# One more mask per group of five units is written to its score bank by ScalarE, in both attentions

**Profile.** One profiled execution on the slowest core, in us unless ns is written; L12 is line 12 of the kernel. 1 busy time (PEld: TensorE's weight loads), 2 busy tenths in 40 slices (PEclk: granted clock), 3 DMA queues, 4 the chain that ended last, 5 costly groups with the idle time before them and its releaser, 6 DMA issues. The chain is left out here.

```text
span 1545.9 us, 27183 instructions
## 1 busy us (share of the span) xinstructions
PE 1278.8 (83%) x7344; PEld 932.0 (60%) x7345; DVE 1034.8 (67%) x3820; ACT 663.1 (43%) x1221; POOL 472.2 (31%) x519
## 2 busy tenths in 40 slices
PE   4625899997934899999999822499999958999998
PEld 2412455554933788888888711245555538999997
DVE  5646788863468455555555456677788358999996
ACT  0511677774404333233232233067777744444442
POOL 1003234531013345445445400103333312233331
PEclk9865899999558899999999955589999989999999
DMA  6277643410471232332323246844242000000000
GB/s 202 74 154 142 170 103 100 97 37 8 170 266 63 36 53 48 51 51 48 54 48 49 43 132 174 121 98 96 74 104 66 2 1 8 18 18 18 18 18 17
DMA packets 123149, 117.80 MB, mean 76 GB/s; under 512 B 25476, under 2 KB 112428, under 8 KB 123052
## 3 DMA queue, kind: packets, MB, share of 16 engines
q1 hardware_dynamic: 109228, 97.76, 24.8%
q0 software_dynamic: 13824, 18.88, 7.5%
HBM read 78.42 MB, written 37.39 MB: 75 GB/s over the span
## 5 line engine op out<-in xcount | busy, mean ns | idle before, releaser
L925 DVE CUSTOM_DVE_ANT_0 a_S<-a_S,a_raw 128x154 f32<-128x154 f32 x1024 | 292.8, 350 | 113.1 <-PE a_S L693 93.2
L892 ACT ACTIVATE a_E<-a_S 128x512 f32<-128x512 f32 x320 | 189.7, 595 | 76.3 <-PE a_S L732 45.2
L693 PE MATMUL a_S<-a_K,a_QS 96*128 96x154 bf16 x1024 | 146.5, 251 | 88.3 <-DMA a_QS<-query_parts 71.4
L693 PEld LDWEIGHTS a_S<-a_K,a_QS 96*128 96x128 bf16 x1024 | 84.5, 104 | 214.3 <-issue 125.2
L1505 POOL DMA_INDIRECT acc_dram<-e_y,e_row_out x72 | 114.0, 1584 | 165.5 <-DVE e_y L1640 156.3
L925 DVE DVE_READ_ACCUMULATOR2_ANT a_rmax<- 128x1 f32 x1024 | 144.5, 141 | 0.0
L1568 PE MATMUL e_yp<-m_W,e_hidT 128*128 x576 | 136.4, 380 | 0.8 <-ACT e_hidT L1603 0.8
L1549 PE MATMUL e_h<-e_W1high,e_xgT 128*128 x288 | 109.3, 420 | 2.9 <-DVE e_xgT L1626 2.9
L1568 PEld LDWEIGHTS e_yp<-m_W,e_hidT 128*128 128x128 f32 x576 | 103.8, 190 | 12.5 <-issue 1.3
L1549 PE MATMUL e_h<-e_W2high,e_xgT 128*128 x288 | 102.5, 396 | 6.1 <-DVE e_W2low L1620 6.1
L732 PE MATMUL a_S<-a_QS,a_K 99*128 99x512 bf16 x256 | 101.0, 395 | 0.0
(11 more groups left out here) (267 smaller groups left out, 2865.9 us busy)
## 6 DMA issues: line engine op xcount, KB each, us to landing
a_QS<-query_parts SPq DMA_DIRECT2D x288, 64.0 KB, 2.4
query_parts<-q_parts SPq DMA_DIRECT2D x16, 768.0 KB, 3.7
a_QS<-query_parts SPq DMA_DIRECT2D x24, 256.0 KB, 12.0
a_raw<-in_mask SPq DMA_DIRECT2D x16, 308.0 KB, 3.8
X<-in_x SPq DMA_DIRECT2D x4, 1024.0 KB, 11.6
W<-in_w1T SPq DMA_DIRECT2D x8, 512.0 KB, 7.6
xn_dram<-r_xn SPq DMA_DIRECT2D x8, 512.0 KB, 3.0
m_W<-in_w2T SPq DMA_DIRECT2D x8, 512.0 KB
```

The costliest lines, as they stand in the source:

```text
L693: mm = e.matmul(S1[:, v % 2, i * SK:(i + 1) * SK], QS[0:ROWS, k, h, t * P:(t + 1) * P], K[0:ROWS, b % 2, h, :], start=(i == 0), stop=True, ...
L892: e.activation(E[:, g % 2, j + 1, :], S2[:, G % 3, :], ACT.Exp).then_inc(exp_done, 1)
L925: mx = e.tensor_tensor_reduce(s, s, M1[:, k, t, :], 1.0, -3e38, ALU.add, ALU.max, rmax[:, k, t, h:h + 1])
```

**Starting point.**

| what | value |
| --- | --- |
| median of 3 runs | 1544.98 us (1544.86 to 1546.47) |
| profiled execution, own time | 1547.66 us |
| its span | 1545.9 us |
| TensorE busy over the span | 1278.8 us (83%) |
| VectorE busy | 1034.8 us (67%) |
| ScalarE busy | 663.1 us (43%) |
| GpSimd busy | 472.2 us (31%) |
| first attention, about 153 to 375 us: exponentials | 160, 595 ns each |
| the same stretch: masks by bf16 matmul | 128 |
| second attention, about 1005 to 1235 us: masks by fp32r matmul | 192, for 96 units |

**Computes.**

```python
# first attention: 16 heads of 16, context of 154 rows, integer mask
scores = jnp.einsum('bhqd,bhkd->bhqk', Q, K) / jnp.sqrt(jnp.float32(D_K))
scores = jnp.where(mask[:, None, :, :] == 0, NEG_INF, scores)
attn = jax.nn.softmax(scores, axis=-1)
context = jnp.einsum('bhqk,bhkd->bhqd', attn, V)
...
# second attention: float mask, added
scores = jnp.einsum('bhqd,bhkd->bhqk', qh, kh) + encoder_attention_mask
weights = jax.nn.softmax(scores, axis=-1)
ctx = jnp.einsum('bhqk,bhkd->bhqd', weights, vh)
```

**Change tried.** In the first attention `FILLED` takes unit j = 2 in addition to j = -1; in the second it takes j = 0 in addition to j = -1 and 2. For these units ScalarE copies the mask into the bank and TensorE leaves its mask matmul out. In the first attention the copy reads the bf16 mask `M2`, in the second the fp32 mask `raw2`.

```diff
-    FILLED = [u for u, (_, j) in enumerate(UNITS2) if j == -1 or (exact_mask and j == 2)]
+    FILLED = [u for u, (_, j) in enumerate(UNITS2) if j in ((-1, 0, 2) if exact_mask else (-1, 2))]
...
             if UNITS2[u][1] < 0:
                 return M2r[:, n % 2, :]
-            return raw2[:, n % 2, :]
+            return raw2[:, n % 2, :] if exact_mask else M2[:, 0, n % 2, :]
```

**After the run.** The kernel now needs 1.1% less time.

With the change the kernel took 0.9892 of the time before (95% interval 0.9845 to 0.9939), 16.7 us less of 1545.7 us; the median of its executions was 1532.48 us beside 1545.72 us. One of the four executions took 2192.51 us at a mean granted clock of 0.549 and stays out of the ratio; the other three took 1523.57, 1530.48 and 1534.48 us. The predicted 1528 us lies at what the ratio gives (1529 us), and the median in the range.

The account below looks back on a forecast made before the run. TensorE was taken to bound both attentions: 24.3 us of mask matmuls go, a quarter to a third of that is lost to waits, leaving 12.5 and 4.5 us, 17 us in all: 1528 us, between 1519 and 1539.

Parts of the forecast that it names:

- The terms of the sum, 6.7 us and 17.6 us: Mask matmuls leaving TensorE in 32 groups per attention: 32 x 0.21 us in the first, 32 x 0.55 us in the second.
- ScalarE and VectorE stay below the limit, at 87 and 86%: In the attentions, ScalarE rises from 29 to about 32.3 of 37 us, 87%, VectorE to about 86%; neither becomes the limit.
- A quarter to a third of the gain lost to short waits between the score banks, in both attentions: Few score banks between engines bring short waits; about 12.5 us left in the second attention, 4.5 in the first.
- The rival, 1559 us: In the attentions, ScalarE's in-order writes delay exponentials TensorE needs: 38 us added against 24.3 saved; slower had chance 0.08.
- The sum over the rest: Outside the two attentions: the forecast gave no term; its 17 us came from the attentions alone.

**Why the prediction was right, and where a step of it failed.**

The main cause of the outcome: TensorE was without a gap in both attentions, and every matmul with a mask that leaves its stream shortens the group by what the matmul held. In steady groups that is 0.22 us in the first attention (27.55 to 26.67 us for four) and 0.53 us in the second (7.57 to 7.04 us). With the mask of these units neither multiplied in nor written, the groups were just as short and the second attention took 233.9 us beside 234.3 us with ScalarE's writes. So the gain is TensorE's time, and ScalarE's 64 writes of 0.60 us cost almost nothing.

**The terms of the sum, 6.7 us and 17.6 us.** They were read from the distance between neighbouring starts, 0.21 and 0.55 us, not from the durations of 0.38 and 0.71 us, and held in the steady groups (0.22 and 0.53 us). By stages they are less sharp. The first attention ended 6.9 us earlier in the traced execution of the change; in the traced executions of seven other kernels without these matmuls in the first attention, one of each, it ended 3.4 to 7.2 us earlier. With VectorE's splitting of the maxima (below) shortened to one operation the second attention was 17.8 us shorter, of which about 1 us are waits that the kernel before had there too. By the durations the sum would have been 32 x 0.38 + 32 x 0.71 = 35 us, twice what came.

**ScalarE and VectorE stay below the limit, at 87 and 86%.** As a share of time this held: ScalarE came to 33.3 of 40 us (83%) and VectorE to 34.2 (85%) in the second attention.

**A quarter to a third of the gain lost to short waits between the score banks, in both attentions.** This is the step that failed. 12.5 us were forecast for the second attention and 12.5 measured, but that agreement is luck, as the loss had another cause. It was not spread over many short waits at the banks. In the steady groups of the first attention none of the gain was lost; for that stage 4.5 us were forecast, 6.9 came in the traced execution, and the kernel with the first attention's part alone gained 3.4 us over ten executions (1.1 to 5.7), so there the size is not settled. In the second attention 5.1 us of the 17.6 were missing, and 3.8 of them sat in six groups, one in each of six blocks. Such a group did not get its 0.55 us and took about 0.08 more, for example 8.30 us after 8.24: TensorE reached the transpose of the next block's maxima 0.5 us sooner and waited there, 4.5 us in six waits, for five small operations in which VectorE splits the maxima into bf16 parts. (The four groups behind the first product of the stage lost 1.0 us in place of 2.2, for a reason that is not shown; its start, at the low clock, gave 0.6 us more than the sum has.) With four of the five left out the group took 7.55 us and the stage 229.0 in place of 234.3 us. The five took 1.78 us, 0.6 us of which was time beside GpSimd's residual (bias, maximum with zero, sum into `X`): with that residual shortened they took 1.17 us, the group 7.72 us and the stage 229.0 us. Before the change they were stretched too (1.69 us), but they ended about when TensorE came for them. Placing the transpose one unit later moved the wait to the next maxima and gave back 0.9 us only. An average of 79% busy for VectorE before (31.64 of 40 us) did not show this; its timeline just ahead of the transpose did.

**The rival, 1559 us: each write delays an exponential that TensorE waits for.** With the writes made and the matmuls kept, the plain groups were equal to 0.01 us and the time 1.0027 of before (1.0011 to 1.0042). The writes fall mostly where ScalarE waited for TensorE anyway. The 4 us of that ratio were not found in either attention of the traced execution, and their cause stays open.

**The sum over the rest.** It was left at zero, and in the two traced executions the feed-forward took 2.4 us more after (294.2 beside 291.8 us), in stretches of low granted clock. It may not be scatter: the three traced kernels whose second attention keeps all its mask matmuls had 291.6 to 291.8 us there, the seven others 292.4 to 294.7 us. There is one trace of each, and what would link the two is not shown. In the traced total these 2.4 us cancel the 2.4 us by which the first attention beat its forecast (6.9 for 4.5), so that 1528 us came out so close is in part luck. It also makes the total a poor measure of a part: the kernel with the change in the first attention alone came to 0.9978 of before (0.9963 to 0.9993), although its groups had the full 0.22 us.

**What to carry to other kernels.**

In a stretch where TensorE has no gap, price a removed matmul by the distance from its start to the next one's, not by its duration, and look once through each period of the loop for places where TensorE arrives just behind another engine: there the saving ends. A copy into a PSUM bank can go to an engine with idle time right behind the instruction that frees the bank, where TensorE comes for the bank a few instructions later, as here. When a moved wait comes back under another name, the engine waited for is late at that place, and what slows it there is to be looked for.

**What the runs showed of the hardware.**

**GpSimd stretches small operations of VectorE to its own end.** Three of the five operations with which VectorE splits the maxima (one input, 128x64) took 195 ns with GpSimd idle. Beside the residual one took 0.38 us and one 0.61 us, both ending 0.05 us behind the GpSimd operation that was running (1132.79 and 1133.69 us), and before the change one took 0.72 us. A two-input operation put in their place took 0.70 us in place of 0.22 beside GpSimd's sum of two tiles. Another one kept its 0.23 us (1132.89 to 1133.12) although GpSimd's maximum with zero ran from 1132.37 to 1133.22, and so it was in all six blocks. GpSimd's own sum took 0.82 us in place of 0.73 where VectorE had started at the same time. The maxima, which read one operand from PSUM, kept their length beside GpSimd. The Trainium skill, SBUF — State Buffer, section "SBUF: two separate sides", describes the pair of ports that VectorE and GpSimd share as an exclusive lock: a VectorE operation in a two-port mode, or with two SBUF inputs against a GpSimd operation that reads SBUF, blocks until the holder is done. The trace agrees for the one-input operations, and for the two-input one beside the sum. It does not for the one beside the maximum with zero: by the rule that one would have waited for the end of GpSimd's operation, which reads SBUF too, and it did not. Here the measurement decides, and what makes the difference is not shown.

**The feed-forward's clock.** Once TensorE has paused, the granted clock shows its lower level (0.50 of 2.4 GHz, 1.2 GHz), and where these stretches fall differs between the traced kernels. The end of the kernel before, in stretches of 2 us (columns: start and end, length, busy time of PE, PEld, DVE, ACT and POOL, granted clock, DMA share, GB/s):

```profile
1529.90:1531.90 2.00, 0.11 (x2) 0.03 (x1) 1.97 (x4) 1.60 (x2) 0.00 (x0) 0.98 0.19 66
1531.90:1533.90 2.00, 2.00 (x9) 2.00 (x10) 1.61 (x2) 0.00 (x0) 0.22 (x1) 0.50 0.00 0
...
1539.90:1541.90 2.00, 2.00 (x15) 1.73 (x14) 0.00 (x0) 0.00 (x0) 0.00 (x0) 1.00 0.00 0
```

And after:

```profile
1514.70:1516.70 2.00, 2.00 (x10) 1.77 (x10) 0.26 (x1) 0.00 (x0) 1.39 (x1) 0.50 0.00 0
...
1518.70:1520.70 2.00, 0.19 (x1) 0.19 (x2) 0.96 (x1) 0.77 (x1) 0.00 (x0) 1.00 0.22 70
1520.70:1522.70 2.00, 2.00 (x11) 2.00 (x11) 0.00 (x0) 0.00 (x0) 0.00 (x0) 0.51 0.02 4
```

The clock fell once there before and twice after. From 270 to 290 us behind the end of the second attention the mean granted clock was 0.91 in the three traced kernels whose second attention keeps all its mask matmuls, and 0.83 in six of the seven others. Over 19 executions of the kernel before on one chip the mean granted clock went from 0.894 to 0.887 and the time from 1542.76 to 1550.14 us, the lower clock with the longer time (correlation -0.81). A part of a change that is worth 3 us drowns in this, and the distance between two starts in a steady stretch (equal to 0.01 us from kernel to kernel) does not.
